# Half of the last pass moved into the recurrence's second round, with the check behind the last pass

### What is the reference?

```python
def reference(...):
    x = L0_attn_x                                   # (1, 4096, 256)
    xn = _layernorm(x)
    s = mamba_2_layers(xn)                          # hs = associative_scan(a1*a2, a2*b1+b2), 512 channels x 16 states
    g = silu(relu(xn @ W1 + b1) @ W2 + b2)          # one expert
    x = x + s * g                                   # x2 of the kernel
    xn = _layernorm(x)
    # recurrence: h = tanh(xi[t] + h @ Wh.T + bh), t = 0..4095
    s = rnn(xn @ Wi.T + bi, Wh, bh)
    # chunk e of 512 tokens has expert e
    g = silu(gelu(xn @ W1[e] + b1[e]) @ W2[e] + b2[e])   # g2 of the kernel
    return x + s * g
```

### What does the change do?

1. The second half (h = 1) of chunk 6's second expert product leaves the last slot and runs behind the last output product. Its silu is made from a tanh in step 0 of the recurrence and a VectorE operation in step 1, and its store of g2 comes after the loads that were behind it.
2. The order of the steps within `xi` and `hs` is changed, so that the second 16 steps of every segment (the "high half") lie apart. These are not written again in the repeated steps. x2 and g2 come back in halves of 256 KB with 2 KB rows (512 KB with 4 KB rows before), high halves first.
3. From step 31 on, TensorE turns one transposed pair back after each step's matmuls, and VectorE finishes a chunk's high half in every second step.
4. After the steps the low halves are finished, and the check comes behind them. If it fails, the sequential path and a whole last pass run, and the output is stored again.

```diff
 EPILOGUE:
-    [("out", NU - 1, h) for h in range(2)] + [("tr2", NCH - 1, d) for d in range(DT)]
+    [("out", NU - 1, h) for h in range(2)] + [("h2b", NCH - 2, 1)] + [("tr2", NCH - 1, d) for d in range(DT)]

-        def by_step(x, c):
-            return x[c * TC:(c + 1) * TC, :].rearrange("(k j t) d -> j k (t d)", t=NT, j=SEGL // NT)
+        def by_step(x, c, a):
+            return x[c * TC:(c + 1) * TC, :].rearrange("(k a j b) d -> a j k (b d)", a=2, b=2, j=SEGL // NT)[a]

 SyncE:
-            store_g2(last - 1)
             ...
             sp.wait_ge(x2_out, 16 * last)
-            for c in range(4):
-                load_back(x2a, x2_d, c)
+            for c in range(last):
+                load_back(x2a, x2_d, c, 1, back_hi)
             store_x2(last)
-            for c in range(4, last):
-                load_back(x2a, x2_d, c)
+            load_h2(last, 0)
+            store_g2(last - 1)
+            for c in range(last):
+                load_back(x2a, x2_d, c, 0, back_lo)
             load_h1(last, 1)
             sp.wait_ge(g2_out, 16 * last)
-            for c in range(4):
-                load_back(g2a, g2_d, c)
+            for c in range(last):
+                load_back(g2a, g2_d, c, 1, back_hi)
             sp.wait_ge(x2_out, 16 * NCH)
-            load_back(x2a, x2_d, last)
+            for h in range(2):
+                load_back(x2a, x2_d, last, h, back_last)
             load_h2(last, 1)
-            for c in range(4, last):
-                load_back(g2a, g2_d, c)
+            for c in range(last):
+                load_back(g2a, g2_d, c, 0, back_lo)
             ...
+            for c in range(NCH):
+                store(c, 1, hi_ok, c + 1)
+            for c in range(NCH):
+                store(c, 0, fin_ok, c + 1)

 TensorE, behind the last output product:
+            straight(job(-1, ("h2b", last - 1, 1)))
 TensorE, in the steps, behind expert(n):
+                if n >= SEGL - 1:
+                    c, d = divmod(n - (SEGL - 1), DT)
+                    if d == 0:
+                        if c >= 2:
+                            pe.wait_ge(hi_mul, c - 1)
+                        ...
+                    mm = turn_back(PD[:, c % 2], c, 1, d)      # two transposes
+                    if d == DT - 1:
+                        mm.then_inc(hi_tr, 1)
 behind the steps:
+            pe.wait_ge(rnn_tanh, RNN_STEPS)
+            for c in range(NCH):
+                ...
+                for d in range(DT):
+                    mm = turn_back((PD[:, 0], PD[:, 1], PA[:, 0], PA[:, 1])[c % 4], c, 0, d)
+                mm.then_inc(fin_tr, 1)
             (then the check's matmul; before, it stood ahead of all transposes)

 ScalarE:
-            load_set(SILU)
-            silu_g2(last - 1)
             load_set(EXP_TANH)
+            evict(("h2b", last - 1, 1))
             ...
+                if n == 0:
+                    act.activation(flat(zs[:, 2:4, :]), flat(gb[:]), ACT.Tanh).then_inc(late_tanh, 1)

 VectorE:
+            def finish(c, a, bank, mul, ok, n):
+                dve.tensor_tensor(fin_part(c, a), bank, flat(g2a[:, c, 2 * a:2 * a + 2]), ALU.mult).then_inc(mul, 1)
+                dve.wait_ge(mul, n)
+                dve.tensor_tensor(fin_part(c, a), fin_part(c, a), flat(x2a[:, c, 2 * a:2 * a + 2]), ALU.add).then_inc(ok, 1)
 in the steps:
+                if n == 1:
+                    dve.scalar_tensor_tensor(out=flat(gb[:]), in0=flat(zs[:, 2:4, :]), scalar=1.0, in1=flat(gb[:]), ...)
+                if n >= SEGL and (n - SEGL) % DT == 0 and n < RNN_STEPS - 1:
+                    high_half((n - SEGL) // DT)
 behind the steps:
+            high_half(last)
+            for c in range(NCH):
+                dve.wait_ge(fin_tr, c + 1)
+                finish(c, 0, ..., fin_mul, fin_ok, c + 1)
             (the check's five operations)
-            for c in range(NCH):
-                dve.tensor_tensor(fin[c], F, flat(g2a[:, c]), ALU.mult).then_inc(fin_mul, 1)
-                dve.tensor_tensor(fin[c], fin[c], flat(x2a[:, c]), ALU.add).then_inc(fin_ok, 1)
```

More of the change, by code:

```diff
@@ L119, in slot_jobs @@
                 + [(("h1", post, m), 2, 27) for m in range(4)] + [(("h2a", post, h), 5, 38) for h in range(2)]
-                + [(("h1", post, m), 2, 44) for m in range(4, 8)] + [(("h2b", post, h), 6, 50) for h in range(2)])
+                + [(("h1", post, m), 2, 44) for m in range(4, 8)] + [(("h2b", post, 0), 6, 50)])
     if near(s):
@@ L154 @@
             + [("cv", 0, m) for m in range(ET)] + [("dbc", 0)] + [("dl", 0, m) for m in range(2)])
-EPILOGUE = ([("out", NU - 1, h) for h in range(2)] + [("tr2", NCH - 1, d) for d in range(DT)]
+EPILOGUE = ([("out", NU - 1, h) for h in range(2)] + [("h2b", NCH - 2, 1)] + [("tr2", NCH - 1, d) for d in range(DT)]
             + [("wi", NCH - 1, m) for m in range(DT)] + [("h1", NCH - 1, m) for m in range(MH)])
@@ L363, in build @@
             hcur = sb(st, "hcur", [P, DT])
-            rnn_end = sb(st, "rnn_end", [P, 1])
             x2a = sb(st, "x2a", [P, NCH, NT, DM])
@@ L369, in flat, with fin_part @@
             return x.rearrange("p t d -> p (t d)")
-        fin = [flat(t[:]) for t in (p1, p2, p3, gb)] + [flat(t[:, 2 * h:2 * h + 2, :]) for t in (zs, hid) for h in range(2)]
+        fin = [flat(t[:]) for t in (p1, p2, p3)] + [flat(t[:, 2 * h:2 * h + 2, :]) for t, h in ((zs, 1), (hid, 0), (hid, 1), (zs, 0))] + [flat(gb[:])]
+        def fin_part(c, a):
+            return fin[c][:, a * 2 * DM:(a + 1) * 2 * DM]
         PD = psum("PD", [P, BANKS, TC])
@@ L393, in build @@
             "ln2_st", "ln2_mv", "ln2_eps", "ln2_pow", "ln2_nb", "ln2_ok", "yg_ok", "x2_ok", "g_ok", "h_ok", "g2_ok")}
-        rnn_in, back_in = sem("rnn_in"), sem("back_in")
-        rnn_sum, rnn_tanh, rnn_done, flag_ok = sem("rnn_sum"), sem("rnn_tanh"), sem("rnn_done"), sem("flag_ok")
+        rnn_in = sem("rnn_in")
+        rnn_sum, rnn_tanh, flag_ok = sem("rnn_sum"), sem("rnn_tanh"), sem("flag_ok")
         seq_sum, seq_tanh = sem("seq_sum"), sem("seq_tanh")
@@ L401, in build @@
         q_mul, q_ok, x2_mul, ln2_two, bias_half = sem("q_mul"), sem("q_ok"), sem("x2_mul"), sem("ln2_two"), sem("bias_half")
+        late_tanh, back_hi, back_lo, back_last = sem("late_tanh"), sem("back_hi"), sem("back_lo"), sem("back_last")
+        hi_tr, hi_mul, hi_ok = sem("hi_tr"), sem("hi_mul"), sem("hi_ok")
+        again_tr, again_mul, again_ok, again_out = sem("again_tr"), sem("again_mul"), sem("again_ok"), sem("again_out")
         pre_ok, h2_done, half_ok, half_tanh, last_g2 = sem("pre_ok"), sem("h2_done"), sem("half_ok"), sem("half_tanh"), sem("last_g2")
@@ L431, in rows, with place, by_state, by_token_order @@
             return x.rearrange("(t p) d -> p t d", p=P)
-        def by_step(x, c):
-            return x[c * TC:(c + 1) * TC, :].rearrange("(k j t) d -> j k (t d)", t=NT, j=SEGL // NT)
+        def by_step(x, c, a):
+            return x[c * TC:(c + 1) * TC, :].rearrange("(k a j b) d -> a j k (b d)", a=2, b=2, j=SEGL // NT)[a]
+        def place(j):
+            return 2 * (j // 16) + j % 2, j % 16 // 2
         def state(x, j):
[L439 to L446, removed]
+            return x[:, :, :, place(j)[0], place(j)[1], :].rearrange("p c m k -> p m c k")
+        def by_state(x, a):
+            return x.rearrange("p (a b j k) -> p a k j b", a=2, b=2, k=SPC)[:, a]
+        def by_token_order(x, a):
+            return x.rearrange("p (k a j b) -> p a k j b", a=2, b=2, k=SPC)[:, a]
         def xslot(s, m):
@@ L610, in load_xi, with load_back @@
                 sp.dma_start(xi[:, c].rearrange("p m t j k -> p m (t j k)"), xi_d[c]).then_inc(rnn_in, 16)
-            def load_back(dst, src, c):
-                sp.dma_start(flat(dst[:, c]), by_step(src, c)).then_inc(back_in, 16)
+            def load_back(dst, src, c, a, done):
+                sp.dma_start(flat(dst[:, c, 2 * a:2 * a + 2]), by_step(src, c, a)).then_inc(done, 16)
             def next_x(s):
@@ L693, in beside @@
                     load_h1(post + 1, 0)
-                    yield end(s, ("h2b", post, 1), 1)
-                    load_h2(post + 1, 0)
                 if late is not None:
@@ L739, in _, with store @@
             sp.wait_ge(x2_out, 16 * last)
-            for c in range(4):
-                load_back(x2a, x2_d, c)
+            for c in range(last):
+                load_back(x2a, x2_d, c, 1, back_hi)
             store_x2(last)
-            for c in range(4, last):
-                load_back(x2a, x2_d, c)
+            load_h2(last, 0)
+            store_g2(last - 1)
+            for c in range(last):
+                load_back(x2a, x2_d, c, 0, back_lo)
             load_h1(last, 1)
             sp.wait_ge(g2_out, 16 * last)
-            for c in range(4):
-                load_back(g2a, g2_d, c)
+            for c in range(last):
+                load_back(g2a, g2_d, c, 1, back_hi)
             sp.wait_ge(x2_out, 16 * NCH)
-            load_back(x2a, x2_d, last)
+            for h in range(2):
```

(143 more changed lines are left out.)

### What does the profiler show before the change?

How to read it: one execution, slowest core, us unless ns; L and a number is a source line. 1 busy time by engine, 2 the same in 40 slices (tenths; PEclk the granted TensorE clock), 3 DMA queues, 4 the chain that set the end, 5 groups by cost and what they waited for, 6 DMA issues and landing times. The chain is left out here.

```text
span 2278.0 us, 24816 instructions
## 1 busy us (share of the span) xinstructions
PE 1851.8 (81%) x6578; PEld 889.4 (39%) x6578; DVE 1987.9 (87%) x1977; ACT 1414.0 (62%) x2154; POOL 1504.2 (66%) x1190
## 2 busy tenths in 40 slices
PE   5797769789897889789887898878896898777794
PEld 2343323334443344334433344333433344233484
DVE  0799999989998899888998899988999899998655
ACT  3666656658665676757666576747767476655421
POOL 0667777867776687776767677766877677775400
PEclk9798989899998999989998999989998899977897
DMA  3223232523324242423334243242324232244242
GB/s 118 76 70 97 69 107 56 156 66 121 92 71 150 77 125 82 145 82 94 82 107 137 65 144 86 79 134 89 104 81 153 66 80 70 47 127 157 80 123 93
DMA packets 107527, 225.47 MB, mean 99 GB/s; under 512 B 10286, under 2 KB 30510, under 8 KB 105596
## 3 DMA queue, kind: packets, MB, share of 16 engines
q1 hardware_dynamic: 107388, 223.87, 33.9%
HBM read 131.03 MB, written 25.69 MB: 69 GB/s over the span
## 5 line engine op out<-in xcount | busy, mean ns | idle before, releaser
L1350 DVE TENSOR_TENSOR_SCAN ring<-PA,carry,bx 128x512 f32<-128x512 f32 x1024 | 1258.3, 1269 | 94.5 <-ACT PA L1254 84.2
L1648 POOL TENSOR_TENSOR ring<-ring,crep 128x1024 f32<-128x1024 f32 x512 | 1208.8, 2361 | 40.9
L1254 ACT ACTIVATE PA<-dx,acol 128x512 f32<-128x512 f32 x1024 | 690.4, 687 | 530.7 <-DVE ring L1350 477.6
L1338 DVE TENSOR_TENSOR bx<-UX,brep 128x1024 f32<-128x1024 f32 x512 | 617.2, 1207 | 90.2 <-PE UX L885 70.3
L1645 POOL COPY carry<-ring 128x2 f32<-128x2 f32 x512 | 108.8, 212 | 457.9 <-DVE ring L1350 454.2
L885 PE MATMUL UX<-u,sel 128*128 128x512 f32 x512 | 285.4, 642 | 51.1 <-POOL u L1636 38.0
L897 PE MATMUL PY<-ring,gather 128*32 128x512 f32 x2048 | 268.3, 646 | 52.7 <-POOL ring L1648 52.7
L792 PE MATMUL PD<-xc,cdiag 128*128 128x512 f32 x512 | 258.9, 637 | 43.5 <-ACT xc L1165 34.0
L792 PE MATMUL PD<-xT,w 128*128 128x512 f32 x352 | 167.4, 608 | 15.7 <-ACT gb L1208 8.5
L803 PE MATMUL PD<-w,hid 128*128 128x256 f32 x704 | 175.5, 385 | 0.0
L792 PEld LDWEIGHTS PD<-xc,cdiag 128*128 128x128 f32 x512 | 102.2, 205 | 186.9 <-issue 186.9
(11 more groups left out here) (148 smaller groups left out, 1686.8 us busy)
## 6 DMA issues: line engine op xcount, KB each, us to landing
dx<-delta SPq DMA_DIRECT2D x256, 256.0 KB, 4.2
brep<-bc_d SPq DMA_DIRECT2D x64, 256.0 KB, 3.8
crep<-bc_d SPq DMA_DIRECT2D x64, 256.0 KB, 3.6
cdiag<-in_cdiag SPq DMA_DIRECT2D x14, 1024.0 KB, 6.0
p<-in_L_attn_x SPq DMA_DIRECT2D x16, 512.0 KB, 5.0
w<-in_h1w SPq DMA_DIRECT2D x16, 512.0 KB, 4.4
w<-in_h2w SPq DMA_DIRECT2D x16, 512.0 KB, 5.4
winx<-in_winT SPq DMA_DIRECT2D x14, 512.0 KB, 4.7
```

Of the source, the lines that this page charges most:

```text
L1254: act.activation(PA[:, g % 3, :], dx[:, k % 3, :], ACT.Exp, scale=acol[:, layer(s), i:i + 1]).then_inc(S["a_ok"], 1)
L1338: dve.tensor_tensor(bx[:, pair % 3], UX[:, k % 2, :].unsqueeze(1).broadcast_to([P, 2, TC]), brep[:, h:h + 2, :], ALU.mult).then_inc(S["bx_ ...
L1350: dve.tensor_tensor_scan(ring[:, g % RING, :], PA[:, g % 3, :], bx[:, g // 2 % 3, g % 2, :], carry[:, layer(s), i:i + 1], ALU.mult, ALU.ad ...
L1648: pool.tensor_tensor(ring[:, g:g + 2, :], ring[:, g:g + 2, :], crep[:, h:h + 2, :], ALU.mult).then_inc(S["mul"], 1)
```

### What were the times without the change?

| what | value |
|---|---|
| median of 3 runs | 2279.67 us (2274.05 to 2279.93) |
| profiled execution, its own time | 2279.78 us |
| its span in the profile | 2278.0 us |
| VectorE / TensorE / GpSimd / ScalarE busy | 87% / 81% / 66% / 62% |
| granted TensorE clock, mean | 0.912 |
| TensorE busy, 2180 to 2200 us | 20.0 of 20 us |
| TensorE busy, 2230 to 2240 us | 6.61 of 10 us |
| VectorE busy, 2250 to 2270 us | 18.50 of 20 us |
| whole span, DMA | 225.47 MB, mean 99 GB/s |

### What did the forecast say?

The tail was taken as bound by a serial chain: gather sums, output product, layer norm, 47 recurrence steps, check and last pass. 2279.7 - 3 - 13 + 5 + 0.7 gave about 2269 us, 2259 to 2279 in 8 of 10 cases.

### What happened to the run time?

Faster: a run takes 0.84% less time than it did.

| | before | changed |
|---|---|---|
| median | 2279.8 us (2274.05 to 2281.18, 4 runs) | 2258.77 us (2255.2 to 2265.13, 4 runs) |
| ratio | | 0.9916, 95% interval 0.9888 to 0.9943 |
| profiled execution, span | 2278.0 us | 2256.8 us |

The kernel is 21 us faster (0.84%; by the interval 13 to 26 us). The shared part up to the last state multiply ends between 2134.4 and 2143.5 us in the eight traces of this study, so single spans differ by some us for that alone. The tail is therefore read from that multiply on, in four stretches, in us. The gate is VectorE's multiplication of the last gather sums by z, which starts once TensorE has made them.

A forecast was written before the change was run, and what follows sets the result against it.

The forecast's parts named there:

- The end: Last tanh to end of kernel: high halves moved into the steps, check hidden under the stores; 13 us off.
- The steps: Recurrence steps: a transpose pair fits TensorE's pause; crowded VectorE steps and split evictions together cost about 0.7 us.
- The start: Start of the tail: chunk 6's second expert half moves behind the output product, into the layer norm; 3 us off.
- The stall for W2: Second half of chunk 7's W2 lands near 2209 while TensorE wants it at 2203; 5 us added.
- rival for a slower kernel: Loads with 2 KB rows run at half the GB/s, W2 35 us late, about 2298 us; slower by over 0.3%: 0.10.

### Why was the prediction right and where it was not?

The forecast was 2269 us, a gain of 10.7; measured were 2258.8 us and 21. Faster was right, the size was half of the truth, and the time lies 0.2 us below the range given, 2259 to 2279. The main cause of the gain is that the second 16 steps of every segment are finished on VectorE while the recurrence still runs: with that work put back behind the steps, and nothing else changed, the kernel took 2267.2 us in place of 2258.8, and the stretch from the last tanh to the end grew from 17.1 to 26.8 us.

**The end (last tanh to end of span), forecast -13, measured -14.9.** The parts were right: seven high halves off VectorE's path (9.3 us at 1.33 each; 9.7 measured by putting them back), the check behind the last pass, smaller last stores (5.2 us after the last add, 7.5 before). The forecast added them up wrongly: eight low halves at 1.36, a last high half of 1.4 and 5 of storing are 17.3 us and not 18.5, and by its own terms the end was to shrink by 14.7 us; it measures 17.1 us. The check was worth more than its own chain of 2.1 us: put ahead of the last pass again it cost 3.1 us, about 0.5 of it VectorE's wait for transposes that then started only behind the check and ran at a lowered clock (1.10 us against 0.66).

**The steps, forecast no loss but 0.7 us with the split evictions, measured none.** A pair of transposes after each step's matmuls left the pace at 1.69 us. From first matmul to last tanh the recurrence took 83.66 us before and 83.05 after, and 82.85 in a second profile of the unchanged kernel; the 0.6 between the first two is a wait for the second half of chunk 7's second expert weight (W2) that the first profile of before has. The evictions in two pieces took 1.16 and 1.11 us against 1.15 and 1.07.

**The start, forecast -3, measured -3.8.** The term was mis-sized a little: its rows gave 2.1 us by which TensorE was late for the gather sums, and 3 was taken without a source for the rest. Freed of the expert half, the sums also split into a half that hides behind GpSimd's last multiply (1.9 us) and a half behind it. With the expert half put back ahead of the output product, the time from GpSimd's last multiply to VectorE's product with the finished sums went from 2.0 back to 5.8 us. In a second profile of the kernel before it was 5.5, which makes the gain 3.4.

**TensorE's clock, missed: -2.3 us.** The prediction called TensorE idle through the layer norm and filled the place at no price, but did not ask what the idling cost. Before, TensorE had nothing for 5.9 us, the granted clock was 0.54 in the next 4 us (0.5 is 1.2 GHz of 2.4), and the eight input-product matmuls took 5.43 us and the transposes 1.94; with the expert half in the gap they took 3.67 and 1.27. Ten matmuls on constants in the same place brought the same 3.67 and 1.28, so it is the filling and not the expert, where the clock held. The Trainium skill, "TensorE: Matmul & The Clock Gate", section "What's actually happening", says that low speed is the default and activity releases it; these traces agree. The filling does not keep the clock up in every execution: of four profiles with the gap filled, three kept 3.67 us and one, that with the high halves behind the steps, had 5.37, with the clock at 0.50 from 2150 to 2152 us. The medians do not bear out the 2.3 us either: the kernel with the expert half put back and the same kernel with the ten matmuls both took 2262.3 to 2262.5 us, and the filled one's profile loses 1.8 us behind its last work, for a reason that stays open. So this term is shown in the stretch and not in the whole time.

**The stall for W2, forecast +5, measured none.** This is the step that failed. The forecast took the queue's 125 to 140 GB/s before as what the queue can do, put 0.7 MB more ahead of W2, and had it land at 2209, 5 us too late for TensorE. It landed at 2199.6, 1.2 us before its use. The bytes were not the mistake: from the store of chunk 6's g2 at 2162.5 to that landing 6.2 MB moved, at 168 GB/s. An estimate from these traces: at 142 GB/s, the mean of the kernel before between W2's issue and landing, the same bytes would have been through at about 2206.4, and TensorE would have waited 5.7 us. (The queue before did not run without a rest either, as the forecast read it: it stood nearly still from 2176 to 2178.5.) What ran was not the old rate: with loads of 256 KB and 2 KB rows the queue moved 162 to 173 GB/s in each 10 us from 2170 to 2200, where with 512 KB and 4 KB rows it moved 113 to 146. Splitting the loads was the only edit to the kernel before in one run, and W2 landed 5.5 us behind its issue in place of 15.4 (12.9 in a second profile of that kernel). In the changed kernel it took 13.7 us, with TensorE wanting it after 14.9. The prediction's rival for a slower kernel, half the rate from smaller rows, pointed the wrong way altogether. The Trainium skill, "Perfetto Trace Analysis", section "DMA Optimizations", says that batching small transfers into larger ones, for example 2 KB into 4 KB or 8 KB, can raise throughput; here the measurement went the other way. Its next point, that splitting may let the task end sooner, goes with what was seen, though there it is meant for idle engines and these had a busy share of half. Row length and size of one load were changed together, so which of the two does it is open.

In sum: -3.8, -2.3, -0.6 and -14.9 make -21.6. Forecast were -3, 0, +5.7 and -13. Of the 11.3 us missed, 6.3 are the stall and the small costs that did not come, 2.3 the clock, 1.9 the end and 0.8 the start.

### What carries over to other kernels?

Independent work can be finished inside a serial loop for nothing, as long as each piece fits the pause of its engine within a step; count that pause for every engine from the rows of a step. Work that is moved into an idle stretch of TensorE may also pay by what runs next, so read the granted clock of the stretch behind the gap. Do not take the rate of a queue for its limit before its loads were tried in other pieces.

### What did the runs show of the hardware?

- Loads from DRAM to SBUF of 256 KB with 2 KB rows moved at 183 and 219 GB/s in two stretches of 10 us; the same bytes in loads of 512 KB with 4 KB rows at 143 and 146, at a DMA busy share of 0.50 to 0.65 in all four.
- The time to landing of the same load varies between executions: W2 landed 13.7 us behind its issue in the changed kernel, and after 5.4 and 5.9 us in two kernels whose program is the same up to there.
- One closing wait for TensorE's sequencer took 2.2 us where the other kernels show 0.2, with no work left on any engine.
